# Bias tables and the row of ones widened from 2 to 128 partitions in a four-layer kernel

**Profiler page.** One profiled execution on the slowest core, in us unless ns is written; L12 is line 12 of the kernel. 1 busy time (PEld: TensorE's weight loads), 2 busy tenths in 40 slices (PEclk: granted clock), 3 DMA queues, 4 the chain that ended last, 5 costly groups with the idle time before them and its releaser, 6 DMA issues.

```text
span 800.5 us, 14420 instructions
## 1 busy us (share of the span) xinstructions
PE 698.0 (87%) x3728; PEld 549.8 (69%) x3729; DVE 501.4 (63%) x1696; ACT 257.0 (32%) x538; POOL 409.3 (51%) x413
## 2 busy tenths in 40 slices
PE   3699999977998999799998989898986899989970
PEld 2577777655886787667776767776765688868850
DVE  4898998787574658547667474746456534634554
ACT  2633333312443444433123030303120133334430
POOL 1114776656777778524237272523425174676770
PEclk9999999986998699899999797979978676789995
DMA  9310111314655577203023141000301264557878
GB/s 321 121 64 26 65 64 67 108 61 136 209 158 182 151 225 230 95 1 52 15 46 86 29 86 28 33 35 21 108 0 54 61 187 130 167 158 221 260 251 314
DMA packets 64843, 92.56 MB, mean 116 GB/s; under 512 B 9464, under 2 KB 49283, under 8 KB 64780
## 3 DMA queue, kind: packets, MB, share of 16 engines
q1 hardware_dynamic: 41392, 41.63, 17.8%
q0 software_dynamic: 18592, 40.18, 16.0%
q10 hardware_dynamic: 4796, 9.99, 4.1%
HBM read 47.34 MB, written 48.59 MB: 120 GB/s over the span
## 4 chain that ended last, share of the span: by engine, by line
PE 57%; DVE 13%; issue 9%; POOL 8%; DMA 4%; ACT 3%; SPq 2%; POOLq 0%; DVEq 0%; ACTq 0%
PE ps L640 6%; PE ps L500 6%; PE ps L503 5%; POOL slots L969 5%; PE ps L487 4%; PE ps L401 4%; PE ps L422 4%; PE ps L501 4%; PE ps L502 4%; PE ps L265 3%; PE ps L266 3%; PE ps L267 3%; DVE work L1150 2%; PE ps L641 2%; DMA work<-chosen 1%
## 5 line engine op out<-in xcount | busy, mean ns | idle before, releaser
L969 POOL DMA_INDIRECT slots<-XNR,IDX x128 | 140.5, 1098 | 136.2 <-DVE IDX L1239 100.9
L1016 POOL DMA_INDIRECT chosen<-work,DEST x160 | 168.8, 1055 | 68.7 <-issue 36.5
L806 ACT ACTIVATE work<-ps,GW 128x256 f32<-128x256 f32 x160 | 67.1, 471 | 142.9 <-PE ps L503 131.4
L487 PE MATMUL ps<-con,work 128*128 128x128 f32 x320 | 58.5, 314 | 9.0 <-issue 4.8
L503 PE MATMUL ps<-be_rows,ones 2*128 x160 | 65.3, 408 | 0.0
L401 PE MATMUL ps<-wout_s,work 128*128 128x256 f32 x256 | 65.1, 399 | 0.0
L500 PE MATMUL ps<-we_h,XH 128*128 x160 | 57.8, 361 | 3.0 <-DVE XL L1418 3.0
L500 PE MATMUL ps<-we_h,win_h 128*128 x160 | 56.6, 354 | 0.0
L878 ACT ACTIVATE work<-ps 128x256 f32<-128x256 f32 x32 | 12.3, 384 | 137.1 <-PE ps L608 77.2
L401 PEld LDWEIGHTS ps<-wout_s,work 128*128 128x128 f32 x256 | 47.8, 197 | 8.0
L640 PE MATMUL ps<-wo_s,work 128*128 128x256 f32 x128 | 52.9, 555 | 0.0
(11 more groups left out here) (186 smaller groups left out, 1649.2 us busy)
## 6 DMA issues: line engine op xcount, KB each, us to landing
work<-slots SPq DMA_DIRECT2D x160, 130.0 KB
work<-chosen ACTq DMA_DIRECT2D x8, 1024.0 KB
slots<-PAD SPq DMA_DIRECT2D x32, 130.0 KB
X<-chosen POOLq DMA_DIRECT2D x8, 512.0 KB, 5.9
out<-X SPq DMA_DIRECT2D x8, 512.0 KB
work<-chosen SPq DMA_DIRECT2D x4, 1024.0 KB, 8.8
X<-x SPq DMA_DIRECT2D x1, 3072.0 KB, 19.2
chosen<-work,DEST POOLq DMA_INDIRECT x160
```

Of the source, the lines that this page charges most:

```text
L487: last = pe.transpose(ET4[j][:, at:at + P], XR[:, 2 * j + v, c * P:(c + 1) * P], ident)
L806: act.mul(YO[:, s, :], GB[j % 2][:, v * D:(v + 1) * D], GW[:, s:s + 1]).then_inc(e_y, 1)
L969: pool.indirect_dma_start(out=slots[half], out_offset=bass.IndirectOffsetOnAxis(ap=IDX[parity][:, j:j + 1], axis=0), in_=XNR[parity][:, t, ...
L1016: pool.indirect_dma_start(out=chosen[half], out_offset=bass.IndirectOffsetOnAxis(ap=DEST[:, s:s + 1], axis=0), in_=YO[:, s, :], in_offset= ...
```

**Starting point.**

| | before |
|---|---|
| median of 3 runs | 808.06 us (806.02 to 816.99) |
| span of the profiled execution (the page states no other time of it) | 800.5 us |
| TensorE busy, matmuls | 698.0 us, 87% |
| TensorE busy, weight loads | 549.8 us, 69% |
| VectorE busy | 501.4 us, 63% |
| GpSimd busy | 409.3 us, 51% |
| ScalarE busy | 257.0 us, 32% |
| bias products of the experts, L503 | 65.3 us, 160 of them, mean 408 ns |
| their weight loads | 31.3 us, mean 196 ns |
| mean granted TensorE clock | 0.885 |

**Computes.**

```python
def layer_a(x):                                  # linear recurrence
    xi = silu(x @ Win + bin_)                    # 256 -> 512
    h  = scan(h * 0.9 + xi[:, :, None] * Bp)     # over the 512 tokens
    y  = einsum(h, Cp) + Dp * xi
    return y @ Wout + bout

def layer_b(x):                                  # linear attention, 16 heads of 16
    q, k, v, u = split(x @ Wqkvu.T + bqkvu)
    q, k = lrpe(silu(q)), lrpe(silu(k))          # times cos and sin of position
    out = layernorm((q @ k.T) @ v) * ln_w + ln_b
    return (u * out) @ Wout.T + bout

def ffn(x):                                      # 8 experts, the best 2 of each token
    gate = softmax(x @ Wg + bg); keep the top 2, renormalised
    return sum over the 2 of gate_e * (x @ We[e].T + be[e])

x = x + layer_a(ln(x)); x = x + ffn(ln(x))
x = x + layer_b(ln(x)); x = x + ffn(ln(x))
```

**Modification.** The tables `be_rows` and `rows` and the stationary `ones2` (with its fp32 source `ones_f`) get 128 partitions in place of 2. GpSimd sets the two tables to zero, before ScalarE writes the high part into their first two partitions; ScalarE waits for these memsets by a new semaphore. The stationary is ones in all 128 partitions, and the tables are zero below the second, so the sums are the same. The matmuls read the same names; each bias product is now 128 partitions deep.

```diff
--- before.py
+++ after.py
@@ -114,9 +114,9 @@
         wq_h, wq_l = sb("wq_h", [P, KD, 4 * D], F32R), sb("wq_l", [P, KD, 4 * D], F32R)
         we_h, we_l = sb("we_h", [P, KD, NE * D], F32R), sb("we_l", [P, KD, NE * D], F32R)
 
-        be_rows, rows = sb("be_rows", [2, NE * D], F32R), sb("rows", [2, ROWS_W], F32R)
+        be_rows, rows = sb("be_rows", [P, NE * D], F32R), sb("rows", [P, ROWS_W], F32R)
         unused = sb("unused", [2, 1])
-        ones_f, ones2 = sb("ones_f", [2, P]), sb("ones2", [2, P], F32R)
+        ones_f, ones2 = sb("ones_f", [P, P]), sb("ones2", [P, P], F32R)
         wout_s, wo_s = sb("wout_s", [P, MI, D]), sb("wo_s", [P, KD, D])
         bc_s, g_s = sb("bc_s", [P, MI * DS]), sb("g_s", [P, MI])
         decay, minus_half = sb("decay", [P, L]), sb("minus_half", [P, T])
@@ -208,6 +208,7 @@
             sem(n) for n in ("win_hi", "win_lo", "wq_hi", "wq_lo", "we_hi", "we_lo"))
         rows_hi, rows_a, rows_done, bc_done, g_done = (sem(n) for n in ("rows_hi", "rows_a", "rows_done", "bc_done", "g_done"))
         before_done = sem("before_done")
+        rows_zeroed = sem("rows_zeroed")
         arg_step, arg_done, trig_done, trig_t, trig_n = (sem(n) for n in ("arg_step", "arg_done", "trig_done", "trig_t", "trig_n"))
 
         st_done, mv_done, rs_add, rs_done = sem("st_done"), sem("mv_done"), sem("rs_add"), sem("rs_done")
@@ -760,7 +761,7 @@
                 we_high(b, parity, turn_)
 
             act.wait_ge(fills_p, 2)
-            act.activation(unused[:, :], ones_f[:, 0:1], ACT.Silu)
+            act.activation(unused[:, :], ones_f[0:2, 0:1], ACT.Silu)
             act.wait_ge(ld_win, 16)
             act.activation(win_h[:], win_raw, ACT.Copy).then_inc(win_hi, 1)
             high_part(0, LN_A, None, 0)
@@ -769,7 +770,8 @@
             inner(0)
             high_part(1, LN_A, a_win, MI)
             act.wait_ge(ld_rows, 16)
-            act.activation(rows[:, :], rows_raw, ACT.Copy).then_inc(rows_hi, 1)
+            act.wait_ge(rows_zeroed, 1)
+            act.activation(rows[0:2, :], rows_raw, ACT.Copy).then_inc(rows_hi, 1)
             act.wait_ge(fills_p, 2)
             act.activation(ones2[:, :], ones_f[:, :], ACT.Copy).then_inc(rows_hi, 1)
             act.wait_ge(ld_con, 16)
@@ -783,8 +785,9 @@
             a_body(B - 3, 1, True, True, True, True, (B - 2) // 2)
             a_body(B - 2, 0, True, False, True, True, B // 2)
             act.wait_ge(ld_be, 32)
+            act.wait_ge(rows_zeroed, 2)
             for h in range(2):
-                act.activation(be_rows[:, h * NE * D // 2:(h + 1) * NE * D // 2], be_raw[h], ACT.Copy).then_inc(rows_hi, 1)
+                act.activation(be_rows[0:2, h * NE * D // 2:(h + 1) * NE * D // 2], be_raw[h], ACT.Copy).then_inc(rows_hi, 1)
             a_body(B - 1, 1, False, False, True, True, B // 2)
             route_columns(B - 2, 0, 0)
 
@@ -993,8 +996,10 @@
             pool.memset(PAD[:, R_TO:R_TO + 1], NOWHERE).then_inc(fills_p, 1)
             pool.wait_ge(fills_p, 7)
             inv_std(0, LN_A)
+            pool.memset(rows[:, :].bitcast(F32), 0.0).then_inc(rows_zeroed, 1)
             inv_std(1, LN_A)
             inv_std(2, LN_A)
+            pool.memset(be_rows[:, :].bitcast(F32), 0.0).then_inc(rows_zeroed, 1)
 
             for h in range(2):
                 pool.dma_start(slots[h][NE * ROOM * P:, :].rearrange("(n p) w -> p n w", p=P),
@@ -1346,7 +1351,7 @@
                                          in1=raw, op0=ALU.mult, op1=ALU.add).then_inc(rows_done, 1)
 
             dve.wait_ge(ld_con, 16)
-            split_rows(0, 1, rows[:, :], rows_raw)
+            split_rows(0, 1, rows[0:2, :], rows_raw)
             dve.tensor_copy(NEXT[:, :], first_slot).then_inc(fills_v, 1)
             dve.wait_ge(ld_x, 16)
             moments(2, LN_A)
@@ -1361,7 +1366,7 @@
             count_slots(0)
             a_body(B - 2, 0, True, False, False, True, True)
             for h in range(2):
-                split_rows(1 + h, 3 + h, be_rows[:, h * NE * D // 2:(h + 1) * NE * D // 2], be_raw[h])
+                split_rows(1 + h, 3 + h, be_rows[0:2, h * NE * D // 2:(h + 1) * NE * D // 2], be_raw[h])
             a_body(B - 1, 1, False, False, False, True, True)
             route_moments(B - 1, 0)
             route_slots(B - 2, 0, 0)
```

**Effect.**

| | before | after |
|---|---|---|
| median of 5 runs | 808.06 us (806.02 to 816.99) | 750.84 us (744.85 to 753.41) |
| span of the profiled execution | 800.5 us | 742.8 us (time 744.85 us) |
| TensorE busy, matmuls | 698.0 us | 586.4 us |
| bias products of the experts | 160, mean 408 ns | 160, mean 292 ns |
| their weight loads, median | 181 ns | 188 ns |

What follows compares the result with a forecast made beforehand. TensorE was taken to bound the kernel nearly everywhere the change acts, with GpSimd's sends close behind in the expert layers. Gains of 27 (experts), 5 (recurrence) and 13 us (attention) sum to 45: 808 - 45 = 763 us, 8 in 10 between 735 and 790.

Steps and rivals of the forecast that it cites:

- a bias product costs about 0.37 us beyond its place in the row: Expert rows on TensorE: 1.21 us between bias products against 0.84 for seven full products; 160 x 0.37 = 59 us for TensorE alone.
- The opposite way: Gap belongs to the bias product's moving table and register-held address; nothing won, memsets delay the start, 811 us.
- the 2-partition stationary does not load behind the running matmul: Bias products on TensorE: the shallow load seems not to overlap, and the next full one waits; about 0.37 us each.
- Experts: Two expert layers: faster products take back GpSimd's waiting for ScalarE's tiles, 15 and 25 us, of which 27 counted.
- GpSimd stands close behind TensorE: Expert layers: GpSimd's sends nearly bound; only 5.8 of 52 us and 12.8 of 71 us is waiting for ScalarE's tiles.
- Attention: Attention: TensorE busy 272 of 295 us, VectorE only 170; of 64 x 0.3 = 19 us, 13 counted.
- a smaller gain: TensorE, waiting for sends, falls to the lower clock more often; no size or separate chance given.
- Recurrence: Recurrence: VectorE busy 124 of 143 us, so of 32 x 0.3 = 10 us, 5 counted.

**Why the forecast was right, and where it was off.**

The forecast was 763 us, range 735 to 790; the kernel took 750.84. The direction and the range held. The main cause is that a 2-partition bias product between 128-partition products made TensorE pay for the change of depth, and with all at 128 that is gone. From one bias product to the next, seven matmuls on, it was 1.21 us before and 0.83 after, while seven matmuls 0.12 us apart take 0.84. With all bias products reading 64 of the 128 partitions it was 1.21 again, and with each 2-partition one of the experts issued twice in a row 1.33, one matmul more and the same 0.37 us. So the step that a bias product costs about 0.37 us beyond its place in the row held at the full clock; at the half clock, which the forecast did not price apart, it was 0.58 (2.08 us before, 1.50 after). The opposite way, that the gap belongs to the moving table or its register-held address and not to the two partitions, fell: those were the same with 64 and with 128 partitions.

The forecast also guessed that the 2-partition stationary does not load behind the running matmul and that the next full one waits in turn. The rows of the weight loads bear this out. Timeline of the loads before, in the pair whose matmuls start at 300.14, 300.45 and 300.67 us:

```profile
300.14 0.18 PEld L503 LDWEIGHTS ps<-be_rows,ones 2*128 2x128 f32 x1
300.45 0.19 PEld L500 LDWEIGHTS ps<-we_h,win_h 128*128 128x128 f32 x1
300.56 0.19 PEld L501 LDWEIGHTS ps<-we_l,win_h 128*128 128x128 f32 x1
```

The shallow load and the full one behind it start together with their own matmuls; the third starts 0.11 us ahead of its matmul, as the loads in the rest of the row do. After, the load of a bias product starts 0.12 us ahead as well (288.03 against 288.15).

The forecast put 27 us of the gain into the expert layers, 5 into the recurrence and 13 into the attention. Measured were 16.7, 3.6 and 39.8 us, with 2.4 us given back in the tail.

**Experts, too much.** The step was to take GpSimd's waiting for ScalarE's tiles as time that faster products can take back: its share in one window of each layer, scaled up to 15 and 25 us, and of these 40 us 27 were counted. Over the whole first layer there were only 10.4 us of such waiting before the sends, and after the change 5.2 were still there; in the second it fell from 21.8 to 12.2. The layers gained 4.7 and 12.0 us. Lines of GpSimd and of TensorE's waits in the first expert layer after (the first fence: line, operation, count | busy us, mean ns | idle before, releaser; the second: who waited for whom, us, times, longest):

```profile
L1021 POOL DMA_INDIRECT chosen<-work,DEST x80 | 87.8, 1098 | 26.0 <-issue 20.8 <-ACT work L809 5.2
L972 POOL DMA_INDIRECT slots<-XNR,IDX x16 | 15.7, 984 | 4.8 <-issue 3.9 <-ACT work L809 0.9
```

```profile
PE ps L488 <- DMA work<-slots: 15.7, 9, 3.8
```

Sends and scatters with their issue fill 87.8 + 20.8 + 15.7 + 3.9 = 128 of 139 us. TensorE's busy time fell by 28.6 us, from 133.0 to 104.4, and most of that became idle time: it waited 15.7 us for the rows of the next pair, where it was 3.1 before. VectorE, which works out the gates of a pair before it releases the loads of later rows, waited 28.0 us for earlier sends to land, against 22.9 before. The check is the kernel with all bias products left out: 138.2 and 127.6 us for the two expert layers, against 138.8 and 129.4. That GpSimd stands close behind TensorE there was right; only the size was off. For the second layer the runs show that the bias products no longer set its length, and not what does.

**Attention, far too little.** Of the 19 us of gaps (64 of some 0.3 us) only 13 were counted, since TensorE was not busy all the time. The stage went from 297.6 to 257.8 us. Its time at the half clock, 2 x (1 - mean granted clock) x length, fell from 65 to 21 us. With half of that taken off, as an estimate of the length at the full clock, 265 and 248 us are left, so the work fell by 17 us, nearly all of the gaps. The other 22 us, the clock's, were not in the sum at all. The forecast named the clock only as a way to a smaller gain, through more waiting. It went the other way. With the 96 bias products outside the experts 2 deep again and the experts' 128 deep, the attention was back at 298.0 us, the clock at 0.89, and the kernel took 790.44 us.

**Recurrence, about right:** 3.6 of 5 us. From its first bias product on it was 146.8 us in place of 152.7, but that product came 2.3 us later. The two memsets that set the tables to zero took 0.94 and 1.81 us of GpSimd.

Ten us too much in the experts and 27 too little in the attention had opposite signs and partly cancelled, so the total looks better than its terms. That it missed by 12 us and not by 27 is luck.

How sure the clock's 22 us are: the attention with 2-deep bias products had 65, 66 and 46 us at the half clock in three kernels, with 64-deep ones 53, with those of the keys and values alone 2 deep 38, with 128-deep ones 21 and 37, and with none 36, each from one execution. Every wholly shallow one lies above every deep one, but the step is between 5 and 22 us of time, depending on the pair, and the 21 us are those of the fastest execution of the changed kernel. Stretches at the half clock of 10 us or more, read in windows of 1 us, were five, five and two in the three with 2-deep products, two with 64-deep ones, one with the keys and values alone, none and one with 128-deep ones, and none without any. Why the clock follows the depth is not shown here.

**What to carry to other kernels.**

Look at the distance between starts around any matmul whose stationary has fewer partitions than its neighbours; if the step there is wider than in the rest of the row, padding the operand with zeros to the full depth cost TensorE nothing here beyond the product's own place of 0.12 us, and GpSimd two memsets of 0.94 and 1.81 us. Half the depth was as bad as two rows, so pad fully. Before adding up such gaps, ask for each stage which engine comes next: here the stage with a quarter of the products gave two thirds of the time, because in the first expert layer the sends took over, and in the attention the clock rose besides.

**What the runs showed of the hardware that was not expected.**

The granted clock did not follow TensorE's busy share. With each 2-partition bias product of the experts issued twice, the first expert layer had a mean granted clock of 0.52 over 225.0 us with TensorE busy for 219.5 us of them, and the kernel took 911.55 us for 160 more matmuls. In the kernel before, that layer had 0.88 with 133.0 of 143.5 us busy. So more shallow products, and not more idle time, went with the lower clock in this one execution; why is not shown. The busy time of the trace does not show the gaps, as the durations of the matmuls overlap them: a shallow product of 0.38 us at 300.14 us lasts beyond the next start at 300.45.

A 2-partition weight load took 181 ns (median), a 64-partition one 183 and a 128-partition one 188. That agrees with the Trainium skill, TensorE: Matmul & The Clock Gate, LDWEIGHTS, which has the load go by columns and not by rows. So the shallow load saved nothing, and its cost lay in the order around it: it and the next load did not start ahead of their matmuls.
